# A conv and Fourier kernel on eight cores: the fp16 scale of the mixed waves taken from their largest value instead of from a sum of squares of the weights

## The edit

The squares on ScalarE and the self products on TensorE go, with the reciprocal square root. The selection no longer scales: it applies the plain mask. The left over row is copied out unscaled (`last_row_copy`). The scale now comes from the largest absolute mixed value: VectorE reduces the first four banks' selection, the fifth bank and the left over row to one maximum per partition each, TensorE sums those over the partitions, and their sum serves as the bound. Only then are all halves made, by channels (`DO`: the first 8, then 24) instead of by banks, and `rows_back` takes the left over row as its last term.

```diff
-DS = 2.0 ** 5
+DMAX = 2.0 ** 13
...
-            def squares(n):
-                for k in range(4):
-                    act.wait_ge(corner_ld[k], 32)
+            def u_out(s, parts):
                 act.wait_ge(blended, 2 * S - 1)
-                a, b = SQUARES[n:n + 2]
-                room = SQ_COLS * (n % SQ_ROOMS)
-                if n >= SQ_ROOMS:
-                    act.wait_ge(squares_done, n - SQ_ROOMS + 1)
-                nc.scalar.activation(u_room[:, room:room + b - a], corn_flat[:, a:b], ACT.Square, accum_out=square_sums[:, n:n + 1]).then_inc(squares_done, 1)
-            def u_out(s, parts):
-                act.wait_ge(squares_done, len(SQUARES) - 1)
                 act.wait_ge(u_ps, 2 * s + 1)
                 for n, v, q in parts:
                     ins = nc.scalar.mul(wave_part(s, v, q), u_values(s, 0), const("sign")[:, n:n + 1])
                 ins.then_inc(u_scalar, 1)
-            def last_row_high():
-                act.wait_ge(dsc_done, 1)
+            def last_row_copy():
                 act.wait_ge(last_done, 1)
                 act.wait_ge(zeroed, ALL_CLEARED)
                 for t in range(Q):
                     n = len(range(t, K1, 4))
-                    ps = last_ps[C * t:C * t + QB, 0:C * n].rearrange("p (l o) -> p o l", l=n)
-                    ins = nc.scalar.mul(d16[0:QB, :, t:K1:4], ps, dsc[C * t:C * t + QB, 1:2])
-                ins.then_inc(d16_hi, 1)
-                act.wait_ge(d16_hi, 1)
-                nc.scalar.copy(d16[64:64 + QB], d16[0:QB]).then_inc(d16_copy, 1)
+                    ins = nc.scalar.copy(dlast[:, :, t:K1:4], last_ps[C * t:C * t + QB, 0:C * n].rearrange("p (l o) -> p o l", l=n))
+                ins.then_inc(last_copied, 1)
+            def last_row_high(p, done):
+                act.wait_ge(last_copied, 1)
+                nc.scalar.mul(d16[p:p + QB, :, 0:K1], dlast, dsc[0:QB, 1:2]).then_inc(done, 1)
             def d_start(a):
-                act.wait_ge(dsc_done, 1)
                 act.wait_ge(m_ps, a + 1)
+                if a == 4:
+                    act.wait_ge(largest_done, 1)
                 n = LE[a + 1] - LE[a]
                 ps = mix_ps[a][:, 0:n * P].rearrange("p (l k o) -> p k o l", l=n, k=KR)
-                nc.scalar.mul(dsel[:, :, LE[a]:LE[a + 1]], ps[:, 0], mask_sc[:, 0:1]).then_inc(d_first, 1)
-            def d_high(a):
-                if a == 0:
-                    act.wait_ge(zeroed, ALL_CLEARED)
-                act.wait_ge(d_selected, a + 1)
-                ls = slice(LE[a], LE[a + 1])
-                nc.scalar.copy(d_hl[:, 0, :, ls], dsel[:, :, ls]).then_inc(dh_done, 1)
+                nc.scalar.mul(dsel[:, :, LE[a]:LE[a + 1]], ps[:, 0], const("mask")[:, 0:1]).then_inc(d_first, 1)
+            def d_high(n):
+                a, b = DO[n]
+                nc.scalar.mul(d_hl[:, 0, a:b, 0:K1], dsel[:, a:b, 0:K1], dsc[:, 1:2]).then_inc(dh_done, 1)
...
-            squares(0)
...
             d_start(0)
-            last_row_high()
+            last_row_copy()
             for a in range(1, 5):
                 d_start(a)
-                d_high(a - 1)
+            act.wait_ge(d_selected, 5)
+            act.wait_ge(dsc_done, 1)
+            d_high(0)
+            last_row_high(0, d16_hi)
+            d_high(1)
+            last_row_high(64, d16_copy)
...
-            def mixed_norm():
-                dve.wait_ge(gram_ps, 1)
-                nc.vector.scalar_tensor_tensor(out=unread_gram[:], in0=gram[:], scalar=1.0, in1=const("ident"), op0=ALU.mult, op1=ALU.mult,
-                                               accum_out=square_sums[:, NSQ - 1:NSQ]).then_inc(sq_rhs, 1)
+            def largest_in_last_bank():
+                dve.wait_ge(m_ps, 5)
+                nc.vector.tensor_reduce(largest[:, 0:1], mix_ps[4][:, 0:P * (LE[5] - LE[4])], AX_X, ALU.max, apply_absolute_value=True).then_inc(largest_done, 1)
+            def largest_in_others():
+                dve.wait_ge(d_selected, 4)
+                nc.vector.tensor_reduce(largest[:, 1:2], dsel[:, :, 0:LE[4]], AX_XY, ALU.max, apply_absolute_value=True)
+            def largest_in_last_row():
+                dve.wait_ge(last_copied, 1)
+                nc.vector.tensor_reduce(largest[0:QB, 2:3], dlast, AX_XY, ALU.max, apply_absolute_value=True)
             def mixed_scale():
-                dve.wait_ge(sq_sum, 1)
-                step(nc.vector.tensor_reduce(dsc[:, 0:1], sq_ps, AX_X, ALU.add))
-                y, f = rsqrt(dsc[:, 0:1], 1e-30)
-                f /= 1 + 2.0 ** -7
-                nc.vector.tensor_scalar(dsc[:, 1:2], y, f * DS, None, ALU.mult)
-                step(nc.vector.tensor_scalar(dsc[:, 2:3], y, f * DS * WAVE, None, ALU.mult))
-                nc.vector.tensor_scalar(mask_sc[:], const("mask"), dsc[:, 1:2], None, ALU.mult).then_inc(dsc_done, 1)
-                nc.vector.reciprocal(dsc[:, 3:4], dsc[:, 2:3])
+                dve.wait_ge(bound_sum, 1)
+                step(nc.vector.tensor_reduce(dsc[:, 0:1], bound_ps, AX_X, ALU.add))
+                step(nc.vector.tensor_scalar(dsc[:, 2:3], dsc[:, 0:1], 1e-30, 1 / DMAX, ALU.max, ALU.mult))
+                nc.vector.reciprocal(dsc[:, 1:2], dsc[:, 2:3]).then_inc(dsc_done, 1)
+                nc.vector.tensor_scalar(dsc[:, 3:4], dsc[:, 2:3], 1 / WAVE, None, ALU.mult)
                 dve.wait_ge(dsc_done, 1)
             def last_row_low():
+                dve.wait_ge(last_copied, 1)
                 dve.wait_ge(d16_hi, 1)
-                for t in range(Q):
-                    n = len(range(t, K1, 4))
-                    ps = last_ps[C * t:C * t + QB, 0:C * n].rearrange("p (l o) -> p o l", l=n)
-                    hi, lo = (d16[p:p + QB, :, t:K1:4] for p in (0, 32))
-                    ins = nc.vector.scalar_tensor_tensor(out=lo, in0=ps, scalar=dsc[C * t:C * t + QB, 1:2], in1=hi, op0=ALU.mult, op1=ALU.subtract)
-                ins.then_inc(d16_all, 1)
+                nc.vector.scalar_tensor_tensor(out=d16[32:32 + QB, :, 0:K1], in0=dlast, scalar=dsc[0:QB, 1:2], in1=d16[0:QB, :, 0:K1],
+                                               op0=ALU.mult, op1=ALU.subtract).then_inc(d16_all, 1)
             def d_select(a):
                 ps = mix_ps[a][:, 0:n * P].rearrange("p (l k o) -> p k o l", l=n, k=KR)
                 sel = dsel[:, :, LE[a]:LE[a + 1]]
                 for k in range(1, KR):
-                    if k == KR - 1 and a == 4:
-                        nc.vector.scalar_tensor_tensor(out=d_hl[:, 0, :, LE[a]:LE[a + 1]], in0=ps[:, k], scalar=mask_sc[:, k:k + 1], in1=sel,
-                                                       op0=ALU.mult, op1=ALU.add).then_inc(dh_last, 1)
-                    ins = nc.vector.scalar_tensor_tensor(out=sel, in0=ps[:, k], scalar=mask_sc[:, k:k + 1], in1=sel, op0=ALU.mult, op1=ALU.add)
+                    ins = nc.vector.scalar_tensor_tensor(out=sel, in0=ps[:, k], scalar=const("mask")[:, k:k + 1], in1=sel, op0=ALU.mult, op1=ALU.add)
                     if k < KR - 1:
                         step(ins)
                 ins.then_inc(d_selected, 1)
-            def d_low(a):
-                if a == 4:
-                    dve.wait_ge(dh_last, 1)
-                    dve.wait_ge(d_selected, a + 1)
-                else:
-                    dve.wait_ge(dh_done, a + 1)
-                ls = slice(LE[a], LE[a + 1])
-                nc.vector.tensor_tensor(d_hl[:, 1, :, ls], dsel[:, :, ls], d_hl[:, 0, :, ls], ALU.subtract).then_inc(d_done, 1)
+            def d_low(n):
+                a, b = DO[n]
+                dve.wait_ge(d_selected, 5)
+                dve.wait_ge(dh_done, n + 1)
+                nc.vector.scalar_tensor_tensor(out=d_hl[:, 1, a:b, 0:K1], in0=dsel[:, a:b, 0:K1], scalar=dsc[:, 1:2], in1=d_hl[:, 0, a:b, 0:K1],
+                                               op0=ALU.mult, op1=ALU.subtract).then_inc(d_done, 1)
...
-            mixed_norm()
-            mixed_scale()
             dve.wait_ge(zeroed, ALL_CLEARED)
             d_select(0)
+            largest_in_last_row()
+            for a in range(1, 4):
+                d_select(a)
+            largest_in_others()
+            largest_in_last_bank()
+            d_select(4)
+            mixed_scale()
+            d_low(0)
             last_row_low()
-            for a in range(1, 5):
-                d_select(a)
-                d_low(a - 1)
-            d_low(4)
+            d_low(1)
...
-            def gram_products(a, b):
-                if a == 0:
-                    for k in range(4):
-                        pe.wait_ge(corner_ld[k], 32)
-                    pe.wait_ge(nrm2_done, 1)
-                for k in range(a, b):
-                    n = SQUARES[0] % P if k == 1 else P
-                    at = SQUARES[0] - n if k == 1 else P * max(k - 1, 0)
-                    chunk = corn_top[:, at:at + n]
-                    ins = nc.tensor.matmul(gram[0:n, 0:n], chunk, chunk, start=(k == 0), stop=(k == n_gram - 1))
-                if b >= n_gram:
```

(89 more changed lines are left out.)

## The computation

```python
x = x + conv_pair(gn(x))                     # two 3x3 convs whose kernels are gated mixtures of 7 experts
# second half, X = gn(x): 33 x 33 complex modes, forward and back
Px_f, Pt_f = phase(H, 16, -1.0), phase(W, 16, -1.0)
X = einsum('bcnm,in,jm->bcij', gn(x), Px_f, Pt_f)
R = weights_real + 1j * weights_imag          # (32, 32, 33, 33)
out_kept = einsum('bcij,coij->boij', X, R)    # the mixing over channels
x = x + real(einsum('boij,in,jm->bonm', out_kept, Px_i, Pt_i))
```

## Baseline

| | before |
|---|---|
| median of 3 runs | 148.14 us (147.92 to 149.48) |
| the profiled execution's own time | 148.63 us |
| its span, slowest core (6) | 146.7 us (cores 142.0 to 146.7) |
| PE busy | 100.6 us, 69%, 1366 products |
| DVE busy | 116.7 us, 80%, 297 instructions |
| ACT busy | 78.7 us, 54%, 129 instructions |
| POOL busy | 47.8 us, 33%, 59 instructions |
| mean granted TensorE clock of core 6 | 0.907 |

### Its profile

One profiled execution on the slowest core, in us unless ns is written; L12 is line 12 of the kernel. 1 busy time (PEld: TensorE's weight loads), 2 busy tenths in 40 slices (PEclk: granted clock), 3 DMA queues, 4 the chain that ended last, 5 costly groups with the idle time before them and its releaser, 6 DMA issues.

```text
span 146.7 us, 3421 instructions; the slowest of 8 cores (142.0 to 146.7 us)
## 1 busy us (share of the span) xinstructions
PE 100.6 (69%) x1366; PEld 69.4 (47%) x1366; DVE 116.7 (80%) x297; ACT 78.7 (54%) x129; POOL 47.8 (33%) x59
## 2 busy tenths in 40 slices
PE   0012634895379920799579899986988199899960
PEld 0011020454135510355345457986888098588850
DVE  3458999999997999999999969993688574788570
ACT  4004992094706991068916689985890822343620
POOL 4000895036320999107534632352000000000640
PEclk9999987999969995569977999999999857999999
DMA  4999999999991000000690000799029100003485
GB/s 129 234 291 297 337 329 332 330 337 345 317 350 62 0 0 0 4 0 2 117 190 19 4 0 0 178 234 236 9 50 248 28 4 4 0 7 85 146 242 175
DMA packets 11648, 20.81 MB, mean 142 GB/s; under 512 B 6832, under 2 KB 9264, under 8 KB 10416
## 3 DMA queue, kind: packets, MB, share of 16 engines
q1 hardware_dynamic: 11632, 20.59, 48.4%
HBM read 15.87 MB, written 4.72 MB: 140 GB/s over the span
## 4 chain that ended last, share of the span: by engine, by line
DVE 48%; PE 31%; issue 9%; DMA 5%; SPq 1%; POOL 1%; ACT 1%; DVEq 0%
PE bank L1200 6%; DMA sml<-in_small 5%; DVE o_room L789 5%; PE bank L1253 4%; PE bank L1118 4%; PE bank L1069 4%; DVE g_a L700 4%; DVE kwacc L758 3%; PE bank L1134 3%; DVE bst L806 3%; DVE w2n L765 3%; DVE o_room L790 3%; PE bank L1113 3%; DVE w1n L765 3%; DVE xin L797 2%
## 5 line engine op out<-in xcount | busy, mean ns | idle before, releaser
L1069 PE MATMUL bank<-g_a,w1s 128*64 128x480 f16 x90 | 22.1, 403 | 10.0 <-DVE xin L797 7.6
L1069 PE MATMUL bank<-o_room,w2n 128*64 128x480 f16 (+1 forms) x90 | 21.8, 399 | 5.0 <-DVE o_room L790 5.0
L1070 PE MATMUL bank<-o_room,w2s 128*64 128x480 f16 (+1 forms) x90 | 21.9, 399 | 0.0
L1070 PE MATMUL bank<-g_b,w1n 128*64 128x480 f16 (+1 forms) x90 | 21.4, 396 | 0.0
L1069 PEld LDWEIGHTS bank<-g_a,w1s 128*64 128x64 f16 x90 | 10.2, 119 | 19.4 <-DVE w1s L768 11.0
L363 POOL TENSOR_TENSOR o_room<-o_room 128x480 f16<-128x480 f32 (+3 forms) x16 | 12.2, 762 | 21.7 <-ACT o_room L461 21.0
L459 ACT ACTIVATE o_room<-bank,kb,wsc 128x480 f32<-128x480 f32 (+2 forms) x12 | 8.0, 680 | 17.6 <-PE bank L1070 11.3
L1069 PEld LDWEIGHTS bank<-o_room,w2n 128*64 128x64 f16 x90 | 10.3, 120 | 14.4 <-issue 9.5
L416 POOL TENSOR_TENSOR o_room<-t_hl,o_room 96x384 f32<-96x384 f32 x4 | 4.0, 994 | 38.0 <-ACT t_hl L560 38.0
L426 ACT ACTIVATE norm<-xin,nrm 128x576 f32<-128x576 f32 (+1 forms) x6 | 6.1, 1019 | 14.6 <-DVE nrm L682 14.6
L1200 PE MATMUL bank<-corn,u 128*32 128x128 f32 x272 | 11.1, 332 | 3.7 <-issue 3.1
(11 more groups left out here) (156 smaller groups left out, 272.4 us busy)
## 6 DMA issues: line engine op xcount, KB each, us to landing
corn<-in_corners SPq DMA_DIRECT2D x6, 1088.0 KB, 21.6
corn<-in_corners SPq DMA_DIRECT2D x2, 1360.0 KB, 32.7
xin<-in_x SPq DMA_DIRECT2D x6, 384.0 KB, 8.2
x_scratch<-xin SPq DMA_DIRECT2D x8, 288.0 KB, 7.9
o_room<-x_scratch SPq DMA_DIRECT2D x2, 1152.0 KB, 8.4
out<-o_room SPq DMA_DIRECT2D x2, 576.0 KB, 4.1
out<-o_room SPq DMA_DIRECT2D x4, 288.0 KB, 3.7
wx<-in_weights SPq DMA_DIRECT2D x2, 384.0 KB, 8.2
```

The lines of the kernel that those rows point to most:

```text
L1069: nc.tensor.matmul(ps[0:64, 0:ng[0] * W], left[:, wp, d, :], lo[:, gp, a:a + ng[0], d:d + W], **edge)
L1070: ins = nc.tensor.matmul(ps[64:128, 0:ng[1] * W], right[:, wp, d, :], hi[:, gp, a:a + ng[1], d:d + W], **edge)
```

## A guess before measuring

The prediction took TensorE to set the time around the mixing, with late code as the largest items. Plus 3.8 and minus 4.0 gave about -0.2 us: 147.8 us, 8 in 10 between 144.8 and 151.2.

## Timing with the edit

The kernel now needs 3.1% more time.

The changed kernel takes 153.47 us (152.23 to 153.63) where the kernel before, in runs beside it, takes 148.52 us: a ratio of 1.031, 95% interval 1.025 to 1.038. It is slower, and outside the forecast range. The times are medians of all executions; the ratios leave out executions in which the cores of one die ran slower than the others, so they are not exactly the quotients of the medians.

A forecast was written before the change was run, and what follows sets the result against it.

The forecast's parts named there:

- the longer tail: Between mixing and back transform: reductions, fifth bank, scale steps, last term's wait and lower clock, plus 3.8 us in sum.
- The stall, forecast to halve: In the middle of the mixing's products on TensorE: about half of the 3.15 us "issue" goes in the likeliest case.
- code that arrives late: Mixing on TensorE: the 3.15 us "issue" and the slow products behind it, read so as an inference.
- the slow products behind it: Mixing: 159 products at 47 ns against 30 ns for the first 64; half of that 2.6 us cost goes.
- strongest way to the slower side: Mixing and tail: the stall stays as long wherever it falls, only the added tail remains, 150.9 us.
- work that mostly fills idle time: Squares on ScalarE and self products on TensorE: removing them mostly frees idle time.
- 1 us off the path: Ahead of the mixing: removing the old scale's product, which the mixing waited for, saves 1 us.
- The start of the back transform: Behind the mixing: moves from 2.0 us to about 4.3 us after its end, plus 2.3 us.
- the two reductions: Behind the mixing: reductions of 480 and 256 elements, estimated at 0.6 and 0.4 us.
- The wait of the first group's last term: Back transform: the term waits for four ScalarE pieces, another 1 us.
- Two pieces of 544 elements: ScalarE ahead of the first group's last term: two of the four pieces, 0.55 us each.
- The lower clock, allowed 0.5 us: Back transform: TensorE idles during the last term's wait; 0.5 us allowed for a lower clock behind it.

## Looking back

### Why the prediction was wrong

It forecast 147.8 us as the balance of about 4.0 us saved and 3.8 us added; the kernel took 153.47 us. Both sides were mis-sized in the same direction: by the stages of the traces 2.0 us were saved and 5.6 added.

The main cause is that the longer tail was not paid for. The scale is now found after the mixing, and every half of the mixed waves waits for it. Taking that step alone, from a kernel without the old scale's work (constant scale) to the changed kernel, lengthens the program by 2.35 us, and by 2.6 us with the reload of a residual, which runs during the mixing, held back until the mixing is done; adding the tail to the kernel before, with the old scale's work left in, lengthens it by 3.5 us (medians of the cores). The removal, which was to pay for the tail, paid nothing: alone it measured 149.45 us against 148.87, because a stall of TensorE stayed and moved with it to a worse place. With that stall taken away by holding the reload back, the removal alone gives 3.35 us, and the whole change is 0.75 us shorter than the kernel before with the reload held back (one trace each, where such medians can differ by some 0.4 us). So the 3.5 us by which the traces differ are the tail together with a stall that kept the removal from paying.

**The stall, forecast to halve, stayed.** The prediction took the 3.15 us without work in the middle of the mixing for code that arrives late. That reading was right: with the reload of the second image's residual (1.15 MB), which runs at the same time, held until the mixing was done, the wait vanished on all eight cores, and in the changed kernel it ends on every core 2.5 to 2.7 us after the start of a 16 KB instruction packet that comes when the reload is nearly through. The step that failed is that a shorter program would halve the stall and the cost of the slow products behind it, 3 us together: the stage that holds both became 1.1 us shorter (17.7 to 16.6). The stall still lasts 2.0 to 3.0 us (1.7 to 3.2 before) and moved forward instead: before, it stood behind the left over row and some 15 products of the next bank, after behind 38 of the row's 68 products. That is 30 + 15 = 45 products earlier in the mixing, and 80 + 45 = 125 earlier in the whole program. With the squares and self products put back into the changed kernel the stall was back behind 13 to 15 products of the bank. The Trainium skill, "Runtime: NRT & Kernel Launch", section "Instruction fetch mechanics", states that code comes in blocks of 16 KiB, 256 instructions, and that crossing into one costs little that is not hidden. The traces agree on the size (10 instruction packets, 0.16 MB, in the profile after), and the shift of 125 products, each a load and a multiply, is near one such block; they do not agree on the cost, which is 2 to 3 us here while the reload runs, and the measurement decides.

**The place of a stall was not priced.** Before, the left over row was finished when the stall came, so ScalarE and VectorE made its halves during it. After the removal the row is cut in the middle. In the kernel with the removal alone its halves, 4.5 us on ScalarE and VectorE, then began 3.1 to 5.1 us after ScalarE's first piece of the first bank (0.27 us before), and the selection of the other banks queued behind them: 21.4 us from the first wave part to the back transform instead of 20.0. The stall itself was also longer there (2.3 to 4.1 us); why is open. The prediction named the unmoved stall as its strongest way to the slower side, at 150.9 us; it counted that as no gain in the mixing and not as a loss.

**The removed work was not only filler.** The prediction took squares and self products as work that mostly fills idle time. Its "1 us off the path" came out at 0.9 us in the stage ahead of the wave parts, where an earlier stall of 1.0 to 2.0 us in the row products went. But in that stage the mean granted clock was 0.75 to 0.87 on every core of the five kernels without this work; with it, it was 1.00 on all cores of two kernels and on seven cores of the third. And without the mixing's stall the old scale's own chain is what the program waits for: the kernel before with the reload held back gained nothing (149.63 us). TensorE stood idle for 3.88 us ahead of the back transform on its slowest core, and behind that gap a lower clock took 1.3 us back. The kernel without the old scale and with the reload held back ran in 145.81 us. So the old work costs 3.35 us once the stall is gone; beside the stall, which the change did not remove, most of that was hidden.

**The start of the back transform, forecast 2.3 us later, came 2.1 us later** after the mixing (from 2.3 to 4.4 us in the median; after, it is 4.4 or 4.5 us on every core, before 2.3 us on five cores and 2.9 to 3.8 on three). This step was right, and so were the two reductions, 0.65 and 0.41 us for 0.6 and 0.4.

**The wait of the first group's last term, the left over row's, was forecast at 1 us and was 1.4 to 1.6 us.** That is the way from the first back product to the first column product at full clock, 3.6 us on one core of the changed kernel and 3.8 us with idle products added, against 2.2 before. Two pieces of 544 elements, forecast at 0.55 us, took 0.76 and 0.77 us, and four pieces stand in a row on ScalarE.

**The lower clock, allowed 0.5 us, cost 1.9 us.** The prediction hoped to win half of the slow mixing products' cost back. Before, those products ran at the lower clock on five cores (0.62 over 7.5 us on the slowest). After, the products behind the stall run at 30 ns on the slowest core instead of 47, but on seven of eight cores the first ones of the mixing run at the lower clock instead (96 in 4.25 us). In the tail a lower clock came on top: TensorE's gaps of 0.8 to 1.2 us there are followed on seven of eight cores by a mean granted clock of 0.50 to 0.81 between the first back product and the first column product, where it was 1.00 before. With idle products in those gaps the clock was full on all cores, and the two stages gave 1.2 and 0.7 us back.

What stays open: the shares hold only for the order given. The 2.35 us of the tail and the 1.15 us of the removal come out otherwise in the other order, where the tail alone cost 3.5 us and the removal on top of it nothing. They are medians of the cores in one execution each; by the time of the slowest core the tail alone cost 6.0 us (154.87 against 148.87). The medians of the full change and the kernel before differ by 4.95 us, of which the traces show 3.6. And a removal with the stall brought to another place by padding alone was not tried.

### What to carry to other kernels

Ask of work that looks like filler whether it is hidden by something else; a stall on another engine can hide a whole chain, and only with the stall gone (here by one wait, 148.92 to 145.81 us together with the removal) does the removal pay. Do not count on a stall of late code to shrink because the program gets shorter: here it moved, and what matters is which work is ready on the other engines when it comes. A value that every later step needs should be known before the last product is done; if it must come behind it, price the gaps it makes for TensorE at the lower clock as well.

### What was not expected of the hardware

A stall of 2 to 4 us on TensorE, at the same product on all eight cores of a kernel, came and went with one 1.15 MB transfer that TensorE does not use: 2.0 to 3.0 us with it, none without. In the traces its end comes 2.5 to 2.7 us after the start of one 16 KB instruction packet, which starts 3.9 to 4.5 us after the first mixing product with the transfer and 0.9 to 1.3 us without. And gaps that are short each, 1.1, 1.0 and 0.8 us with other products between them, were followed by a mean granted clock of 0.50 from the first back product to the first column product on five of eight cores.
